# Query loads spread over five steps, and an attention program for TensorE without a loop

### What does this kernel compute?

```python
def attn(x, ...):                     # x: (2, 2048, 256), 16 heads of 16
    scores = einsum('bhld,bhrd->bhlr', Q, K) * scale
    scores = scores + einsum('bhld,lrd->bhlr', Q, rel_k)   # rel_k = relative_k[r - l + 255]
    attn = softmax(scores)
    out = einsum('bhlr,bhrd->bhld', attn, V) + einsum('bhlr,lrd->bhld', attn, rel_v)
    return out @ Wo.T + bo

xn = layernorm(x)
s = attn(xn)                          # the change acts here
g = silu(ffn(xn))                     # a transformer layer with a mixture of experts
return x + s * g
```

### Which lines change?

The query load is cut into three helpers. In a group's body the two query pairs are issued in steps 0 and 1, the query parts in step 2 and the class constants in steps 3 and 4, each behind that step's value tile and key tile; before, all five stood at the head of step 0. VectorE masks the pairs in step 4 and not in step 2. TensorE's 64 groups are written out, so group numbers and the numbers it waits for are constants.

```diff
-            def load_q(g, g2):
+            def load_query(g, g2):
                 row = dr["qs"][ds(g, 1), :].rearrange("a (p n) -> (a p) n", n=W)
                 sp.dma_start(qst[0:QROWS, g2, :], row).then_inc(S[f"q{g2}"], 16)
-                for cl in range(2):
-                    at = QROWS + cl * PARTS
-                    src = dr["cs"][ds(g, 1), cl].rearrange("a q h l -> (a q) (h l)")
-                    sp.dma_start(qst[at:at + PARTS, g2, :], src).then_inc(S[f"q{g2}"], 16)
-                for q in range(2):
-                    src = bass.AP(dr["qp"].tensor, (g * 2 + q) * (DK * W), [[0, 8], [W, DK], [1, W]])
-                    sp.dma_start(qbd[:, g2, q], src).then_inc(S[f"qbd_load{g2}"], 16)
+
+            def load_constants(g, g2, cl):
+                at = QROWS + cl * PARTS
+                src = dr["cs"][ds(g, 1), cl].rearrange("a q h l -> (a q) (h l)")
+                sp.dma_start(qst[at:at + PARTS, g2, :], src).then_inc(S[f"q{g2}"], 16)
+
+            def load_pair(g, g2, q):
+                src = bass.AP(dr["qp"].tensor, (g * 2 + q) * (DK * W), [[0, 8], [W, DK], [1, W]])
+                sp.dma_start(qbd[:, g2, q], src).then_inc(S[f"qbd_load{g2}"], 16)
...
             def body(gg, g2, ahead):
                 for j in range(NI):
-                    if j == 0 and ahead == 2:
-                        sp.wait_ge(S["scored"], START + (gg + 1) * NI)
-                        load_q(gg + 2, g2)
                     load_value(gg, gg % NI, j)
                     p = j + NX + KEY_LEAD
                     if ahead and p < NI:
                         load_key(gg + 1, (gg + 1) % NI, p, START + (gg + 1) * NI + p + 1 - NK)
                     elif ahead == 2:
                         load_key(gg + 2, (gg + 2) % NI, p - NI, START + (gg + 2) * NI + p - NI + 1 - NK)
-
-            load_q(0, 0)
-            load_q(1, 1)
+                    if ahead == 2 and j == 0:
+                        sp.wait_ge(S["scored"], START + (gg + 1) * NI)
+                    if ahead == 2 and j < 2:
+                        load_pair(gg + 2, g2, j)
+                    elif ahead == 2 and j == 2:
+                        load_query(gg + 2, g2)
+                    elif ahead == 2 and j < 5:
+                        load_constants(gg + 2, g2, j - 3)
+
+            for g in range(2):
+                load_query(g, g)
+                for part in range(2):
+                    load_constants(g, g, part)
+                    load_pair(g, g, part)
...
@@ TensorE
-            with pe.Fori(0, NC - 1) as c:
-                for i in range(NI):
-                    body(c * NI + i, i, 2)
-            for i in range(NI):
-                body(NG - NI + i, i, min(NI - 1 - i, 2))
+            for gg in range(NG):
+                body(gg, gg % NI, min(NG - 1 - gg, 2))
...
@@ VectorE, body
-                    if ahead == 2 and j == 2:
+                    if ahead == 2 and j == 4:
                         diagonal(gg + 2, g2)
```

### Where does the old version spend its time?

How to read it: one execution, slowest core, us unless ns; L and a number is a source line. 1 busy time by engine, 2 the same in 40 slices (tenths; PEclk the granted TensorE clock), 3 DMA queues, 4 the chain that set the end, 5 groups by cost and what they waited for, 6 DMA issues and landing times. The chain is left out here.

```text
span 4223.0 us, 214016 instructions
## 1 busy us (share of the span) xinstructions
PE 3081.2 (73%) x89508; PEld 2550.2 (60%) x89508; DVE 3082.5 (73%) x3648; ACT 2272.2 (54%) x2665; POOL 816.7 (19%) x1300
## 2 busy tenths in 40 slices
PE   4775662603888898778888887888888789888622
PEld 2332441303677787667777766777777678777612
DVE  3665552395888788888878898888789888888712
ACT  1111220123776666777766676666667767666600
POOL 0112223200112211221112212211122121112300
PEclk9887776756899999999999998999999899999956
DMA  5665211315444444444444444444444444444243
GB/s 101 155 152 147 60 50 61 100 37 170 125 124 118 109 119 115 130 123 120 124 109 118 117 121 127 120 116 117 115 116 127 125 128 120 114 120 118 63 138 105
DMA packets 570030, 482.70 MB, mean 114 GB/s; under 512 B 204614, under 2 KB 437311, under 8 KB 568853
## 3 DMA queue, kind: packets, MB, share of 16 engines
q1 hardware_dynamic: 525974, 446.17, 38.6%
q0 software_dynamic: 38912, 19.01, 1.8%
q10 hardware_dynamic: 4224, 4.19, 0.3%
HBM read 394.07 MB, written 77.23 MB: 112 GB/s over the span
## 5 line engine op out<-in xcount | busy, mean ns | idle before, releaser
L1181 ACT ACTIVATE slots<-spp 128x1024 f32<-128x1024 f32 x1024 | 1049.2, 1026 | 898.2 <-PE spp L992 896.4
L1259 DVE TENSOR_TENSOR mxr<-mxr,slots 128x1024 f32<-128x1024 f32 x896 | 1093.5, 1220 | 313.1 <-ACT slots L1181 309.7
L1265 DVE TENSOR_TENSOR slots<-slots,mb 128x1024 f32<-128x1024 f32 x1024 | 1246.6, 1219 | 43.2 <-ACT mb L1192 39.1
L1185 ACT ACTIVATE slots<-slots 128x1024 f32<-128x1024 f32 x1024 | 1082.7, 1058 | 1.8 <-DVE slots L1265 1.2
L1240 POOL DMA_DIRECT2D relative_sums<-rsum x1024 | 577.4, 564 | 2530.0 <-DVE rsum L1286 2385.3
L992 PE MATMUL spp<-qst,kt 102*128 102x64 bf16 x16384 | 677.3, 195 | 240.3 <-DVE qbd L1277 195.7
L1001 PE MATMUL spp<-qbd,tks 128*128 128x64 f16 x23040 | 786.7, 192 | 61.1 <-issue 60.3
L1039 PE MATMUL pvps<-slots,vt 128*17 128x128 f32 x16384 | 670.3, 281 | 175.4 <-ACT slots L1185 91.8
L992 PEld LDWEIGHTS spp<-qst,kt 102*128 102x128 bf16 x16384 | 565.8, 99 | 349.3 <-issue 330.7
L1001 PEld LDWEIGHTS spp<-qbd,tks 128*128 128x128 f16 x23040 | 729.3, 97 | 73.4 <-issue 71.7
L1030 PE MATMUL ro<-tvs,slots 128*32 128x64 f32 x30720 | 582.7, 225 | 159.8 <-DMA vt<-v_rows 93.8
(11 more groups left out here) (168 smaller groups left out, 2284.2 us busy)
## 6 DMA issues: line engine op xcount, KB each, us to landing
kt<-k_parts SPq DMA_DIRECT2D x1024, 192.0 KB
vt<-v_rows SPq DMA_DIRECT2D x1024, 68.0 KB, 2.5
qbd<-q_pair SPq DMA_DIRECT2D x128, 256.0 KB
kt<-in_sel SPq DMA_DIRECT2D x1024, 12.0 KB
relative_sums<-rsum POOLq DMA_DIRECT2D x1024, 4.0 KB, 2.3
v_rows<-vs SPq DMA_DIRECT2D x48, 272.0 KB, 3.6
q_parts<-part SPq DMA_DIRECT2D x96, 128.0 KB, 2.0
k_parts<-part SPq DMA_DIRECT2D x96, 128.0 KB, 2.0
```

Of the source, the lines that this page charges most:

```text
L1181: nc.scalar.activation(slot(g2, SCORE[m]), spp[:, m % 2], ACT.Copy).then_inc(S["stored"], 1)
L1185: nc.scalar.activation(slot(g2, USE[m]), slot(g2, USE[m]), ACT.Exp).then_inc(S["prob"], 1)
L1259: nc.vector.tensor_tensor(mx[:], mx[:], slot(g2, SCORE[m]), ALU.max).then_inc(S["mxd"], 1)
L1265: nc.vector.tensor_tensor(tile, tile, mb[:, g2], ALU.subtract).then_inc(S["sub"], 1)
```

### How long did it take before?

| | before |
|---|---|
| median of 3 runs | 4229.9 us (4219.71 to 4232.93) |
| profiled execution, its own time | 4224.65 us |
| its span in the trace | 4223.0 us |
| TensorE, VectorE busy in 1080 to 4000 us (attention) | 2471.65, 2461.55 us of 2920 |
| ScalarE busy in the same stretch | 2039.90 us |
| granted TensorE clock in it | 0.97 in 1802 to 2541 us |
| DMA share in it | 0.44 in 1802 to 2541 us |

### What did the forecast say?

TensorE was taken to set attention's pace, VectorE close behind. Two thirds of the 89.8 us wait, 60 us, less a little for a tile still late, gave 55 us, to 4175 us, between 4130 and 4215 us.

### Did it help?

Faster: a run takes 1.6% less time than it did.

The kernel now takes 4160.07 us (median of 4 runs, 4156.14 to 4162.49) against 4224.85 us for the kernel before, timed alongside: a ratio of 0.9843, with a 95% interval of 0.9826 to 0.9861, or 65 us less. The profiled execution took 4162.49 us; its trace spans 4160.8 us.

A forecast was written before the change was run, and what follows sets the result against it.

The forecast's parts named there:

- TensorE waits for the first value tile of a group, 89.8 us: Attention: TensorE's own largest stall with a named cause is a group's first value tile, 89.8 us in 30 waits.
- The tile is late because some 700 KB stand ahead of it on the queue: Attention, group start: the first value tile is issued behind the whole query load, some 700 KB, so TensorE finds it missing.
- Nearly all of the 89.8 us goes, since a tile never has more than 256 KB ahead and is asked for three steps early: Attention: with spread loads, at most 256 KB before later value tiles and requests three steps early, nearly all 89.8 us goes.
- Five steps still suffice for the loads, and masking later costs nothing: Attention: the query is needed only seven steps into the group, so five loading steps suffice; masking two steps later costs nothing.
- TensorE's longer text is worth some 10 us: Attention: longer text removes only the loop's returns, two or three of about 4 us; some 10 us, partly within 89.8.
- Two thirds of the waiting comes back; VectorE takes the rest: Attention: where a group has few bands VectorE paces, so two thirds of 89.8 us comes back, 60 us.
- The other side: Attention: spread loads delay second and third value tiles half a microsecond, 32 us over 64 groups; 4262 us; slower 0.07.

### Why it got faster, and where the prediction missed

The main cause: five query loads, issued in a row ahead of a group's first value tile, made that tile late in two ways, by the time SyncE's program took to issue them and by the time their bytes took; the change spreads them behind later tiles. With the spread loads alone the kernel took 0.9849 of the time before, almost all of the change's 0.9843; with TensorE's text alone it took 0.9974.

**TensorE waits for the first value tile of a group, 89.8 us.** Right: with the change no wait on a first tile is left; the 2.9 us still put down to the same line of the kernel are on later tiles.

**The tile is late because some 700 KB stand ahead of it on the queue.** Half of it. The bytes cost some 3 us: behind the loads the tile took 4.9 us (even groups) and 5.5 us (odd groups) from issue to landing, and 1.9 and 2.2 us once it went first. But that alone made no wait where the tile was issued early. With SyncE's loop over two groups written out as text, and the same five loads still ahead, the tile took about 6 us to land, yet TensorE waited 2.7 us for it in all, since it was issued a median of 11.5 to 13.1 us ahead of the need. The prediction had no term for the program's own pace: each return of the loop issued nothing for about 3 us, and the five issues took 3.1 to 5.5 us, against 2.3 us written out (that run takes both away together). So the tile was issued only 3.6 us ahead in even groups, where 73.6 of the 89.8 us lay. The return by itself does little: with the loop kept and no query loads at all, 6.1 us of waits remained. How the waits divide between issue time and bytes was not separated. The Trainium skill, "Runtime: NRT & Kernel Launch", section "Instruction fetch mechanics", says that a taken branch out of the loaded window forces a fetch before execution goes on. The trace agrees, with 2.9 to 3.4 us at every second group and 0.2 us in the groups between; of the profile's two queues for instructions, one carried 214 packets in the kernel before and 56 with SyncE's program written out, the other 706 in both.

**Nearly all of the 89.8 us goes, since a tile never has more than 256 KB ahead and is asked for three steps early.** Missed: 43.1 us remained, 28.5 of them on the second tile of a group, nearly all in even groups, behind the loop's return, a second stop of 1.9 us (both as timed in one such group) and a query pair. The three steps were not there: three steps are some 8.5 us (2915 us for 1,024 steps), and in even groups the second tile was issued a median of 5.5 us ahead of the need, once 0.3 us after it. That the second tile has little slack is also shown by the order alone: with the five loads moved in a block behind the first tile, the wait was 79.6 us, all on the second, and the time 0.9972.

**Five steps still suffice for the loads, and masking later costs nothing.** Right: in the attention stretch VectorE stood still 0.0 us ahead of the masking before and after (the 6.2 and 6.3 us of the whole kernel lie ahead of that stretch), and no wait of TensorE on a query load appears.

**TensorE's longer text is worth some 10 us.** Right in size: alone it gave 0.9974 of the time, 0.9952 to 0.9996, or about 11 us. The forecast's sum of 55 us has no term for it.

**Two thirds of the waiting comes back; VectorE takes the rest.** Missed, in the other direction. The waits on value tiles fell by 46.7 us (89.8 to 43.1), and the attention stretch by 72 us. TensorE stood still 43.8 us less, so about all of the wait came back, and it was busy 28.2 us less with the same 86,190 matmuls. The second part is the clock: in this stretch TensorE was busy for 129.6 us at the lower of its two clock levels before and for 74.0 us after, and half of the 55.6 us between them is 27.8 us. In the kernel before, around a 5.68 us wait (stretch, length, busy time of the five engines, granted clock, DMA):

```profile
2624.30:2629.90 5.60, 0.00 (x0) 0.00 (x0) 5.36 (x8) 3.13 (x5) 1.26 (x3) 0.50 0.73 175
2629.90:2632.00 2.10, 2.07 (x72) 2.04 (x76) 1.39 (x2) 0.00 (x0) 1.01 (x2) 0.50 0.68 190
2632.00:2640.00 8.00, 7.70 (x241) 6.58 (x234) 2.60 (x4) 3.65 (x4) 4.49 (x8) 0.81 0.44 112
```

The granted clock is 0.50 (1.2 GHz) while TensorE stands still and in the 2.1 us behind it, and then rises. It had fallen at 2621.4 us, 2.9 us ahead of this wait, after standstills of 0.3 to 1.2 us; in the longest wait, 6.68 us from 1783.4 us, it fell 1.7 us into the wait. The 64 matmuls behind this wait took 1.94 us; 64 of the same kind with no wait ahead took 1.10 us:

```profile
2629.93 1.94 PE L1030 MATMUL ro<-tvs,slots 128*32 128x64 f32 x64 [5.68 <-DMA vt<-v_rows]
...
2636.62 1.10 PE L1030 MATMUL ro<-tvs,slots 128*32 128x64 f32 x64
```

The Trainium skill, "TensorE: Matmul & The Clock Gate", section "HAM oscillation — how this bites in real kernels", describes the same pattern, matmuls that start at half clock behind each wait for a transfer; the 1.94 us behind this wait agree. So in these two traces the waits went together with slow matmuls, and removing them paid both.

**The other side: the second and third tiles are delayed, while VectorE takes the gain.** The first half happened, 43.1 us on the second and later tiles; the second did not, as VectorE's wait for scores fell with TensorE's, from 303.5 to 245.2 us.

The forecast of 55 us came near the 65 measured partly by luck, as two errors offset each other: half of the waits went, not nearly all, but in the attention stretch of these traces what went was worth about one and a half times its length, not two thirds. That price is not a constant. With the spread loads alone the waits fell by 68.7 us and the time by some 64 us; with SyncE's program written out and the loads left in place they fell by 87.1 us and the time by some 33 us. Why the second paid so much less stays open. Where the rest of the some 118 us that the query loads cost (measured by leaving them out) now lies is only partly shown: 43.1 us are the waits on the second and later tiles; the remainder was not isolated.

### What carries over to other kernels?

When a transfer lands late, read two times: how far ahead of the need its queue's program issued it, and how long it took from issue to landing. Gaps between issues, and above all the return of that program's loop, are in the queue's timeline; bytes ahead of the transfer show in its landing time. Moving a block of issues behind the tile in need only hands the lateness to the next tile; spread it so that each step carries one extra issue. Do not price a TensorE wait by its length: over three edits here the kernel's time fell by 0.4, 0.9 and 1.4 us for each microsecond of wait that went.

### What did the runs show of the hardware that was not expected?

- The queue's program had little time to spare. In the kernel before it waited for TensorE only 248.6 + 56.9 us of 2,780; written out as text, the same loads left it waiting 845.7 + 491.7 us, and the block of five issues shrank from between 3.1 and 5.5 us to 2.3 us in the middle.
- A faster queue program did not pay in full. With SyncE's program written out, the waits on value tiles fell from 89.8 to 2.7 us, yet the kernel gained only 0.8%. TensorE's unnamed standstill at its two value products grew from 127.6 to 197.4 us (53.2 + 74.4 against 103.8 + 93.6). On one and the same chip, the attention stretch took 2,913 us in that run against 2,919 us with TensorE's text alone, whose waits were 89.9 us, and TensorE was busy no less, 2475.39 against 2466.59 us, of that 143.0 against 137.6 us at the lower clock level.
